# The selective scan of a two-layer network: C spread by DMA into a ring, three PSUM banks for B, and for 4 of 16 states the drive made on GpSimd

## The chip, the cores and the metric

One core of a Trainium2 chip runs the whole program. The metric is the device time of one execution in microseconds (us). Five engines run beside each other, each in its own order, and meet at semaphores: TensorE (PE in the rows), VectorE (DVE), ScalarE (ACT), GpSimd (POOL) and SyncE (SP), which here only issues DMAs. On-chip data lie in SBUF, and in eight PSUM banks of 128 x 512 float32, which GpSimd can't reach.

## The reference

The network adds six stages to x, 4 sequences of 1024 tokens with 256 features: a mixture of experts, attention, a second mixture, a macaron feed-forward block, the selective scan, and the feed-forward block again. Only the scan is changed. It computes

```
A = -exp(A_log)                                  # 256 x 16
delta, B, C = split(norm(x) @ x_proj_w.T, [64, 80])   # 64, 16 and 16 columns
delta = softplus(delta @ dt_proj_w.T + dt_proj_b)     # 256 features
h = exp(delta * A) * h + (delta * x) * B         # per token, 256 x 16 states
y = sum over the 16 states of h * C,  + x * D
```

Here x is the normalized input; y is added to the network's x. In the texts, *decay* is exp(delta * A), *drive* is (delta * x) * B, *du* is delta * x, and *hc* is h * C. Since h starts at zero in each sequence and a chunk is 512 tokens, a sequence is two chunks.

## The kernel before

`scan_mixer` (L1851) takes the 4096 tokens in 8 chunks of 512. Features lie on partitions (two halves of 128, m = 0 and 1), tokens along the free axis. A chunk has 16 states of two halves, so 32 *slots*, s = 2 x state + half. For each slot ScalarE makes the decay (`slot`, L2180) into a ring of four buffers; VectorE multiplies du by B (`drives`, L2019) and runs the recurrence as one scan instruction (`scans`, L2032) into a ring of four h buffers; GpSimd multiplies by C (`hc`, L2115), and TensorE adds hc into `y_ps` with an identity matrix (`collect`, L2276). In even chunks the scan starts from zero, and GpSimd keeps its last column for the next chunk (`state`, L2111); in odd chunks it starts from that column.

B and C of one state are one row each, and every partition needs that row. TensorE spreads it with a matmul against a selecting matrix `pick_bc` (`spread`, L2266 to L2269), from a transposed copy `bcT` whose values are split into three bfloat16 parts. B stays in one of two PSUM banks, where VectorE reads it; the half-1 drive is written over it, the half-0 drive goes to the bank `drive0`. C goes to the bank `c_ps` and ScalarE copies it to SBUF (`c_bc`, L2176).

The next chunk is prepared beside the current one, in steps hung on slot numbers: VectorE's statistics (L1975 to L1984) behind state 1, ScalarE's normalization, TensorE's transposes into the two `misc` banks (`turn_half`, L2231, after slots 7 and 8), the projections `low` and `bc` (L2237, L2243, slots 12 to 14), VectorE's split of B and C into parts (`split_bc`, L1991 to L1999, behind state 8), the projection to delta (`steps`, L2252, slot 17), ScalarE's biases, exponentials and logarithms (slots 23 to 26), and VectorE's `a_delta` (`soft`, L2007, behind states 12 and 13). State 0 of the next chunk is run before the old chunk is ended. Then VectorE makes y + x * D (`out`, L2048), TensorE transposes it (`turn_out`, L2287), and VectorE adds it to x (`add`, L2057), all before state 1. Chunks 0 to 5 run in a loop of two chunks, 6 and 7 are written out.

Every engine's order is the order of the code. A wait holds everything behind it on its engine; the ones the change touches are the scan's wait for hc of four slots earlier, GpSimd's wait for y of four slots earlier, and

```
if n == 8:
    split_bc(c, par)
if n in (12, 13):
    soft(c + 1, 1 - par, n - 12)
```

## Time and profile before

| | |
|---|---|
| Runs shown | 2939.89, 2940.07, 2944.61 us; median 2940.07 |
| Profiled execution | 2944.86 us; its span 2943.1 |
| Busy share of the span | PE 87%, DVE 70%, ACT 50%, POOL 26% |
| The scan | from about 1959 to 2560 us of the span (slices 27 to 35 of 40) |
| Its first drive, and the ends of state 0 of chunks 1 and 7 | 1987.35, 2059.5, 2496.6 us |

The page's second part cuts the span in 40 slices of 73.6 us; a digit is a share in tenths:

```profile
PE   6999988599999998699996999976777777599997
DVE  4656668667777773366664688748888888867775
ACT  3233323166666667133332667645555555356664
POOL 1011000023333333101001122106666666611120
DMA  4212126422222221211210111110000000011012
```

In most of the scan's slices VectorE is the fullest engine at 8 tenths, GpSimd is busier than elsewhere at 6, and the DMA engines move next to nothing. In rows of a timeline the numbers are start, duration, engine, line, operation, output<-inputs, shapes and count; a duration can overlap the next instruction's start, so what an instruction costs in a row of them is the distance from start to start. In brackets stands the idle time before it and what ended it. A float32 matmul of this program shows as two MATMUL rows. A stretch lists for each engine its busy time and (x) instructions, then the granted TensorE clock as a share of 2.4 GHz, the DMA engines' busy share and GB/s.

### The profile page before, as it was taken

The numbers are of one execution on the slowest core, as the hardware profiler recorded it, in microseconds if no ns is written. First come the engines' busy times: TensorE is split into PE (matmuls) and PEld (weight loads), VectorE is DVE, ScalarE is ACT, GpSimd is POOL, SyncE is SP. The second block draws the span as 40 slices with busy tenths as digits, with TensorE's granted clock in tenths as the row PEclk, the third lists the DMA queues.
The fourth block names the chain that finished last, engine by engine and source line by source line (L and its number), as shares of the span: only waits on it lengthen the run. The fifth ranks groups of instructions, "written<-read, shape, count | busy, mean of one in ns | idle before, by whom it ended". The sixth has DMA issues, their size and how long they took to land. (4 is left out here: it accounts for less than half of the span.)

```text
span 2943.1 us, 44702 instructions
## 1 busy us (share of the span) xinstructions
PE 2566.3 (87%) x12888; PEld 1660.0 (56%) x12888; DVE 2070.6 (70%) x4112; ACT 1460.4 (50%) x2742; POOL 771.5 (26%) x734
## 2 busy tenths in 40 slices
PE   6999988599999998699996999976777777599997
PEld 5888855244444443588885777752323233277775
DVE  4656668667777773366664688748888888867775
ACT  3233323166666667133332667645555555356664
POOL 1011000023333333101001122106666666611120
PEclk9999999599999999699998999988988888889999
DMA  4212126422222221211210111110000000011012
GB/s 157 65 51 63 62 72 198 95 67 75 68 70 70 69 73 35 95 62 47 68 59 18 58 58 58 38 31 1 1 0 0 0 0 1 1 58 58 29 58 86
DMA packets 128301, 160.07 MB, mean 54 GB/s; under 512 B 20673, under 2 KB 83073, under 8 KB 127825
## 3 DMA queue, kind: packets, MB, share of 16 engines
q1 hardware_dynamic: 128176, 158.60, 18.2%
q8 instruction: 55, 0.90, 0.1%
q14 instruction: 70, 0.57, 0.1%
HBM read 131.91 MB, written 26.25 MB: 54 GB/s over the span
## 5 line engine op out<-in xcount | busy, mean ns | idle before, releaser
L1676 DVE TENSOR_REDUCE a_max_of<-a_a 128x1 f32<-128x512 f32 (+3 forms) x608 | 382.9, 660 | 135.0 <-PE a_a L1756 80.0
L1604 ACT ACTIVATE a_probs<-a_b 128x512 f32<-128x512 f32 (+3 forms) x768 | 334.8, 498 | 145.8 <-PE a_b L1768 113.8
L2115 POOL TENSOR_TENSOR a_hc<-a_h,a_c_bc 128x512 f32<-128x512 f32 x256 | 324.7, 1272 | 103.0 <-DVE a_h L2032 93.5
L759 DVE SCALAR_TENSOR_TENSOR a_hid<-a_u,a_gelu_b,a_gate_bc 128x512 f32<-128x512 f32 x320 | 237.0, 744 | 123.2 <-ACT a_u L934 98.2
L374 ACT ACTIVATE a_silu<-a_x 128x512 f32<-128x512 f32 x160 | 95.6, 597 | 458.7 <-PE a_x L464 458.7
L2276 PE MATMUL a_y<-a_hc,w_ident 128*128 128x512 f32 x512 | 293.0, 678 | 12.5 <-POOL a_hc L2115 11.6
L233 DVE TENSOR_TENSOR a_prod<-a_silu,a_x 128x512 f32<-128x512 f32 x160 | 110.0, 688 | 234.2 <-PE a_x L470 232.9
L934 ACT ACTIVATE a_u<-a_u,w_f_b 128x512 f32<-128x512 f32 x336 | 220.4, 656 | 105.3 <-PE a_u L1034 103.8
L1752 PE MATMUL a_a<-a_k_stack,a_q_stack 96*128 96x512 bf16 (+3 forms) x768 | 236.0, 346 | 38.1 <-DVE a_k_stack L1723 23.2
L1768 PE MATMUL a_b<-a_q_stack,a_k_stack 99*128 99x512 bf16 (+3 forms) x768 | 199.4, 334 | 12.1 <-ACT a_probs L1604 7.0
L2176 ACT ACTIVATE a_c_bc<-a_c 128x512 f32<-128x512 f32 x128 | 76.3, 596 | 249.4 <-POOL a_hc L2115 173.7
L1558 POOL TENSOR_SCALAR_AFFINE_SELECT a_probs<-a_probs 128x512 f32<-128x512 f32 x128 | 81.6, 638 | 421.6 <-ACT a_probs L1604 421.6
L1034 PE MATMUL a_u<-a_gelu_h_hi,f_w_lo 128*128 128x512 f32 x336 | 182.7, 544 | 10.6 <-DVE a_hid L759 10.0
L483 PE MATMUL a_acc<-f_down_lo,a_hid_hi 128*128 128x256 f32 x640 | 181.1, 283 | 7.3 <-DVE a_hid_lo L244 6.8
L1752 PEld LDWEIGHTS a_a<-a_k_stack,a_q_stack 96*128 96x128 bf16 x768 | 73.1, 99 | 200.1 <-DVE a_max_of L1676 144.0
L483 PE MATMUL a_acc<-f_down_hi,a_hid_hi 128*128 128x256 f32 x640 | 179.7, 281 | 0.0
L483 PE MATMUL a_acc<-f_down_hi,a_hid_lo 128*128 128x256 f32 x640 | 179.2, 280 | 0.0
L767 DVE TENSOR_TENSOR a_hid_lo<-a_hid,a_hid_hi 128x512 fp32r<-128x512 f32 x224 | 177.4, 792 | 2.0 <-ACT a_hid_hi L930 1.4
L2276 PEld LDWEIGHTS a_y<-a_hc,w_ident 128*128 128x128 f32 x512 | 101.7, 215 | 125.8 <-POOL a_hc L2115 90.9
L2180 ACT ACTIVATE a_decay<-a_delta,a_a_neg 128x512 f32<-128x512 f32 x256 | 172.4, 712 | 0.1
L1778 PE MATMUL a_o<-a_probs,a_v_group 128*32 128x512 f32 (+3 forms) x1536 | 164.4, 500 | 1.3 <-POOL a_probs L1558 1.2
L930 ACT ACTIVATE a_hid_hi<-a_hid 128x512 fp32r<-128x512 f32 x224 | 140.3, 626 | 48.9 <-DVE a_hid L759 44.5
(246 smaller groups left out, 6125.8 us busy)
## 6 DMA issues: line engine op xcount, KB each, us to landing
a_gate_bc<-gate_rows SPq DMA_DIRECT2D x288, 256.0 KB, 4.4
qk_parts<-a1i_parts SPq DMA_DIRECT2D x96, 128.0 KB
v_rows<-a1i_v_pad SPq DMA_DIRECT2D x8, 1024.0 KB, 5.3
a_v_group<-v_rows SPq DMA_DIRECT2D x16, 512.0 KB, 4.4
a_inv_wide<-den_rows SPq DMA_DIRECT2D x64, 128.0 KB, 2.6
a_q_stack<-qk_parts SPq DMA_DIRECT2D x32, 192.0 KB, 3.0
a_k_stack<-qk_parts SPq DMA_DIRECT2D x96, 64.0 KB, 3.0
a_k_stack<-qk_parts SPq DMA_DIRECT2D x32, 192.0 KB, 3.2
```

The costliest lines, as they stand in the source:

```text
L483: last = pe.matmul(acc[:, t, :], hs[j][:, r, t * P:(t + 1) * P], w["down"][i][:, u, :], start=(u == 0 and t % 2 == 0 and i == 1), stop=(u ...
L759: dve.scalar_tensor_tensor(out=out, in0=act_out, scalar=gelu_b1[:, u:u + 1], in1=gate_bc[:, e, :], op0=ALU.subtract, op1=ALU.mult).then_in ...
L767: dve.tensor_tensor(hid_lo[:, r, :], hid[:, r, :], hid_hi[:, r, :].bitcast(F32), ALU.subtract).then_inc(s_lo, 1)
L934: act.activation(u_ps[:, u % 3, :], u_ps[:, u % 3, :], ACT.Gelu, bias=w["b1"][:, u:u + 1]).then_inc(s_gelu, 1)
L1034: last = pe.matmul(u_ps[:, u % 3, :], w[weight][:, u, :], h[:, par, :], start=start, stop=stop)
L1604: act.activation(probs[:, j % 2, h, lo:hi], b_ps[:, n % 3, lo % HALF:(hi - 1) % HALF + 1], ACT.Exp, scale=float(T) ** -0.5).then_inc(s_exp, 1)
L1676: dve.tensor_reduce(max_of[:, lo // HALF, heads[0]:heads[-1] + 1, i], a_ps[:, n % 2, 0:len(heads) * (hi - lo)].rearrange("p (h k) -> p h k ...
L1752: last = pe.matmul(a_ps[:, n % 2, at:at + hi - lo], qs[par][0:QK_ROWS, h, i * P:(i + 1) * P], ks[par][0:QK_ROWS, h, lo:hi], start=True, st ...
L1768: pe.matmul(b_ps[:, n % 3, at:at + hi - lo], ks[par][:, h, j * P:(j + 1) * P], qs[par][:, h, lo:hi], start=True, stop=True).then_inc(s_B, 1)
L2115: pool.tensor_tensor(hc[:, s % 4, :], h[:, s % 4, :], c_bc[:, (s // 2) % 2, :], ALU.mult).then_inc(s_hc, 1)
L2180: act.activation(decay[:, s % 4, :], delta[:, par, m, :], ACT.Exp, scale=a_neg[:, m, s // 2:s // 2 + 1]).then_inc(s_decay, 1)
L2276: pe.matmul(y_ps[:, m, :], const["ident"][:, :], hc[:, s % 4, :], start=(s < 2), stop=(s >= SLOTS - 2)).then_inc(s_y, 1)
```

## The change

- **C by DMA.** The projection `low` gets 32 more columns, C and B. ScalarE's copy of it to SBUF, now 96 rows, is stored by SyncE to a buffer `c_rows` in device memory, and each row is read back spread over 128 partitions into a ring of 8 buffers, `c_ring`. The C matmuls, the bank `c_ps` and ScalarE's copies go.
- **Three banks for B.** `b_ps` has three banks (`LEAD`); the selecting matrix and the split have B alone. In the misc banks B's projection now comes before `low`.
- **Four states otherwise.** For states 3, 6, 9 and 12 (`BY_POOL`) B too is spread by DMA (`b_ring`), GpSimd makes the drive in SBUF (`pool_drive`), and ScalarE writes the decay to the PSUM banks that held the drive. VectorE has no drive to make there.
- **The end of a chunk.** x * D enters `y_ps` as a matmul with a diagonal matrix. ScalarE copies y (`keep_y`) behind slot 4 of the next chunk, TensorE transposes it behind slots 4 and 5, VectorE adds it behind states 4 and 5.
- **Preparation.** The steps hang on other slots (below), and the loop is written out: 8 chunks in a row.

```diff
+        RING = 8
+        LEAD = 3
+        BY_POOL = (3, 6, 9, 12)
...
+            for c in range(CHUNKS):
+                sp.wait_ge(s_act, used_act(c - 1 if c else None, LOW))
+                sp.dma_start(c_rows[c % 2], low[RANK:RANK + 2 * STATES, :]).then_inc(s_crow, 16)
+                sp.wait_ge(s_crow, 16 * (c + 1))
+                for n in range(STATES):
+                    i = c * STATES + n
+                    if i >= RING:
+                        sp.wait_ge(s_hc, 4 + 2 * (i - RING) + 2)
+                    sp.dma_start(c_ring[:, i % RING, :], c_rows[c % 2, n].partition_broadcast(P)).then_inc(s_c[i % RING], 16)
+                    if by_pool(i):
+                        q = pool_no(i)
+                        if q >= 2:
+                            sp.wait_ge(s_pdrive, KD * (q - 1))
+                        sp.dma_start(b_ring[:, q % 2, :], c_rows[c % 2, STATES + n].partition_broadcast(P)).then_inc(s_bring[q % 2], 16)
...
 (VectorE)
+                if by_pool(i):
+                    dve.wait_ge(s_pdrive, KD * pool_no(i) + m + 1)
+                    decays, driven = drive(i, m), pool_drive[:, m, :]
+                else:
+                    dve.wait_ge(s_drive, KD * dve_no(i) + m + 1)
+                    decays, driven = decay[:, s % 4, :], drive(i, m)
...
             def state_pair(c, par, n, last=False):
                 scans(c, par, n, 0)
-                drives(c, par, n, 1)
+                if not by_pool(n):
+                    drives(c, par, n, 1)
                 if n + 1 < STATES:
-                    drives(c, par, n + 1, 0)
+                    if not by_pool(n + 1):
+                        drives(c, par, n + 1, 0)
...
                 for n in range(1, STATES):
                     state_pair(c, par, n, last)
+                    if c and n in (4, 5):
+                        add(c - 1, n - 4)
                     if not last:
                         if n == 1:
                             norm_stats(c + 1)
-                        if n == 8:
-                            split_bc(c, par)
-                        if n in (12, 13):
-                            soft(c + 1, 1 - par, n - 12)
+                        if n == 9:
+                            split_b(c)
+                        if n in (13, 14):
+                            soft(c + 1, 1 - par, n - 13)
                 if not last:
                     state_pair(c + 1, 1 - par, 0)
-                out(c, par)
-                add(c, par, last)
...
 (GpSimd)
+            def drive_of(c, par, n, m):
+                i = c * STATES + n
+                q = pool_no(i)
+                if m == 0:
+                    pool.wait_ge(s_bring[q % 2], 16 * (q // 2 + 1))
+                pool.wait_ge(s_du, 2 * c + m + 1)
+                pool.tensor_tensor(pool_drive[:, m, :], du[:, par, m, :], b_ring[:, q % 2, :], ALU.mult).then_inc(s_pdrive, 1)
...
-                    if s in (27, 28) and not last:
-                        dus(c + 1, 1 - par, s - 27)
+                    if s % 2 == 1:
+                        for m in range(KD):
+                            if (s + 5 - 2 * m) // 2 in BY_POOL:
+                                drive_of(c, par, (s + 5 - 2 * m) // 2, m)
+                    if s in (28, 30) and not last:
+                        dus(c + 1, 1 - par, (s - 28) // 2)
...
 (ScalarE)
-                    act.activation(c_bc[:, (s // 2) % 2, :], c_ps[:, :], ACT.Copy).then_inc(s_ck, 1)
+                if by_pool(i):
+                    out = drive(i, m)
+                    act.wait_ge(s_h, 4 + 2 * (i - 1) + 1 if m == 0 else 4 + 2 * (i - LEAD) + 2)
...
+                    if c and s == 4:
+                        keep_y(c - 1)
                     if not last:
                         if s == 10:
                             norm_apply(c + 1)
-                        if s in (15, 16):
-                            keep(c, par, TA + s - 15, xnT[:, 1 - par, s - 15, :])
-                        if s == 19:
-                            keep(c, par, LOW, low[:, :])
-                        if s in (23, 24):
-                            biased(c, par, s - 23)
-                        if s == 25:
+                        if s in (16, 17):
+                            keep(c, TA + s - 16, xnT[:, 1 - par, s - 16, :])
+                        if s == 25:
+                            keep(c, LOW, low[:, :])
+                        if s in (27, 28):
+                            biased(c, s - 27)
+                        if s == 29:
                             exps(c)
-                        if s == 26:
                             logs(c)
-                        if s == 27:
-                            keep(c, par, BCT, bcT[:, 1 - par, :])
+                        if s == 31:
+                            keep(c, BT_, bT[:, 1 - par, :])
...
 (TensorE)
+                    if s % 2 == 0 and s // 2 + LEAD < STATES:
+                        spread(c, s // 2 + LEAD)
+                    if not last and s in (28, 29, 30):
+                        spread(c + 1, s - 28)
                     collect(c, par, s)
+                    if c and s in (4, 5):
+                        turn_out(c - 1, s - 4)
                     if not last:
-                        if s in (7, 8):
-                            turn_half(c, par, s - 7)
-                        if s == 12:
-                            project_low(c, par, 1 - par)
-                        if s in (13, 14):
-                            project_bc(par, 1 - par, (2 * (s - 13), 2 * (s - 13) + 1))
-                        if s == 17:
-                            steps(c, par)
-                        if s == 21:
-                            turn_bc(c, par)
-                turn_out(c, par, last)
+                        if s in (8, 9):
+                            turn_half(c, s - 8)
+                        if s in (14, 15, 16, 17):
+                            project_b(c, 1 - par, s - 14)
+                        if s in (18, 19):
+                            project_low(c, 1 - par, s - 18)
+                        if s in (22, 23):
+                            steps(c, s - 22)
+                        if s == 25:
+                            turn_b(c)
```

VectorE's order behind the statistics of chunk 1, before. A scan is printed as SCALAR_TENSOR_TENSOR; `a4_drive0` is the bank of half 0, `a4_b` a bank of B and of the half-1 drive; a REGISTER_ALU computes a number to wait for.

```order
L2032 SCALAR_TENSOR_TENSOR a4_h<-a4_decay,a4_state,a4_drive0 128x512
L2019 TENSOR_TENSOR a4_b<-a4_du,a4_b 128x512
L2015 REGISTER_ALU
L2016 REGISTER_ALU
L2019 TENSOR_TENSOR a4_drive0<-a4_du,a4_b 128x512
L2024 REGISTER_ALU
L2032 SCALAR_TENSOR_TENSOR a4_h<-a4_decay,a4_state,a4_b 128x512
L2032 SCALAR_TENSOR_TENSOR a4_h<-a4_decay,a4_state,a4_drive0 128x512
L2019 TENSOR_TENSOR a4_b<-a4_du,a4_b 128x512
```

The same place after: states 2, 3 and the first scan of 4.

```order
L2070 SCALAR_TENSOR_TENSOR a4_h<-a4_decay,a4_state,a4_drive0 128x512
L2051 TENSOR_TENSOR a4_b<-a4_du,a4_b 128x512
L2070 SCALAR_TENSOR_TENSOR a4_h<-a4_decay,a4_state,a4_b 128x512
L2070 SCALAR_TENSOR_TENSOR a4_h<-a4_drive0,a4_state,a4_pool_drive 128x512
L2051 TENSOR_TENSOR a4_drive0<-a4_du,a4_b 128x512
L2070 SCALAR_TENSOR_TENSOR a4_h<-a4_b,a4_state,a4_pool_drive 128x512
L2070 SCALAR_TENSOR_TENSOR a4_h<-a4_decay,a4_state,a4_drive0 128x512
L2051 TENSOR_TENSOR a4_b<-a4_du,a4_b 128x512
L2051 TENSOR_TENSOR a4_drive0<-a4_du,a4_b 128x512
```

State 3 has its two scans with no drive of its own between them, its decays come from the PSUM banks and its drive from `a4_pool_drive`; the drive of state 4 stands between them.

TensorE's order around the transposes of the next chunk's input (`a4_xn`), before:

```order
L2275 REGISTER_ALU
L2276 MATMUL a4_y<-a4_hc,w_ident 128x512
L2225 REGISTER_ALU
L2229 ISA
L2231 MATMUL a4_misc0<-w_ident,a4_xn 128x128 x4
L2266 ISA
L2267 MATMUL a4_b<-a4_bcT,a4_pick_bc 128x512
L2268 REGISTER_ALU
L2269 MATMUL a4_c<-a4_bcT,a4_pick_bc 128x512
L2275 REGISTER_ALU
L2276 MATMUL a4_y<-a4_hc,w_ident 128x512
L2231 MATMUL a4_misc1<-w_ident,a4_xn 128x128 x4
```

After, in chunk 1, from the sums of slots 6 and 7 on:

```order
L2327 MATMUL a4_y<-a4_hc,w_ident 128x512 x2
L2316 MATMUL a4_b<-a4_bT,a4_pick_b 128x512
L2327 MATMUL a4_y<-a4_hc,w_ident 128x512
L2277 MATMUL a4_misc0<-w_ident,a4_xn 128x128 x4
L2327 MATMUL a4_y<-a4_hc,w_ident 128x512
L2277 MATMUL a4_misc1<-w_ident,a4_xn 128x128 x4
L2316 MATMUL a4_b<-a4_bT,a4_pick_b 128x512
L2327 MATMUL a4_y<-a4_hc,w_ident 128x512 x4
L2316 MATMUL a4_b<-a4_bT,a4_pick_b 128x512
```

The transposes stand one slot later, behind the sums of slots 8 and 9, and wait for the adds of the old chunk, which VectorE now makes behind states 4 and 5. The C matmuls between the sums are gone.

## Rows read from the trace of the kernel before

**Rows 1.** Busy time by stretch: one even chunk segment; sum of six, 2059.5 to 2496.6

```profile
2130.80:2205.70 74.90, 54.53 (x140) 21.89 (x140) 63.40 (x86) 40.08 (x66) 48.38 (x67) 0.86 0.00 0
...
sum 437.10, PE 317.64 PEld 129.49 DVE 384.17 ACT 243.04 POOL 278.58; mean PE 52.94 PEld 21.58 DVE 64.03 ACT 40.51 POOL 46.43
```

**Rows 2.** Waits of VectorE over those six segments: total us, times, longest

```profile
DVE a_drive L2019 <- PE a_b L2267: 22.6, 12, 4.9
DVE a_delta L2007 <- ACT a_z_log L2168: 10.5, 6, 2.0
```

**Rows 3.** Timeline, VectorE: one state, even then odd chunk (start, us)

```profile
2015.94 1.19 DVE L2032 TENSOR_TENSOR_SCAN a_h<-a_decay,a_drive 128x512 f32<-128x512 f32 x1
...
2019.36 1.19 DVE L2032 TENSOR_TENSOR_SCAN a_h<-a_decay,a_drive 128x512 f32<-128x512 f32 x1
...
2539.59 1.26 DVE L2032 TENSOR_TENSOR_SCAN a_h<-a_decay,a_state,a_drive 128x512 f32<-128x512 f32 x1
2540.77 0.68 DVE L2019 TENSOR_TENSOR a_b<-a_du,a_b 128x512 f32<-128x512 f32 x1
...
2541.94 1.28 DVE L2032 TENSOR_TENSOR_SCAN a_h<-a_decay,a_state,a_b 128x512 f32<-128x512 f32 x1
2543.13 1.26 DVE L2032 TENSOR_TENSOR_SCAN a_h<-a_decay,a_state,a_drive 128x512 f32<-128x512 f32 x1
```

**Rows 4.** Timeline: statistics and split on VectorE, GpSimd beside the cast

```profile
1994.94 1.38 DVE L1975 BATCH_NORM_STATS2 a_stats<-x 128x6 f32 x4
...
1997.07 1.22 DVE L2032 TENSOR_TENSOR_SCAN a_h<-a_decay,a_drive 128x512 f32<-128x512 f32 x1
...
2025.23 0.29 DVE L1991 CAST a_bc_parts<-a_misc 128x128 bf16<-128x128 f32 x1
...
2025.47 1.26 POOL L2115 TENSOR_TENSOR a_hc<-a_h,a_c_bc 128x512 f32<-128x512 f32 x1
...
2025.88 0.94 DVE L1995 CAST a_bc_parts<-a_bc_rest 128x128 bf16<-128x128 f32 x1
...
2027.66 1.22 DVE L2032 TENSOR_TENSOR_SCAN a_h<-a_decay,a_drive 128x512 f32<-128x512 f32 x1 [0.26 <-DVE a_bc_parts L1999]
```

**Rows 5.** Timeline, GpSimd: beside a_delta, back to back, state copy

```profile
2119.46 1.63 POOL L2115 TENSOR_TENSOR a_hc<-a_h,a_c_bc 128x512 f32<-128x512 f32 x1 [0.95 <-DVE a_h L2032]
...
2124.73 3.72 POOL L2115 TENSOR_TENSOR a_hc<-a_h,a_c_bc 128x512 f32<-128x512 f32 x3
2128.62 0.19 POOL L2111 TENSOR_TENSOR a_state<-a_h,w_one 128x1 f32<-128x1 f32 x1 [0.17 <-DVE a_h L2032]
```

**Rows 6.** Timeline, TensorE: the sum over states at either clock

```profile
2103.46 2.02 PE L2276 MATMUL a_y<-a_hc,w_ident 128*128 128x512 f32 x4
...
2140.73 0.61 PE L2267 MATMUL a_b<-a_bcT,a_pick_bc 96*128 96x512 bf16 x1 [3.45 <-DVE a_h L2032]
...
2141.56 3.62 PE L2276 MATMUL a_y<-a_hc,w_ident 128*128 128x512 f32 x4
```

**Rows 7.** Timeline, ScalarE: exponentials to the next decay

```profile
2110.74 1.15 ACT L2162 ACTIVATE a_z_exp<-a_z_abs 128x512 f32<-128x512 f32 x2
...
2116.94 0.72 ACT L2180 ACTIVATE a_decay<-a_delta,a_a_neg 128x512 f32<-128x512 f32 x1
```

**Rows 8.** Timeline: the first drive

```profile
1984.44 2.88 POOL L2103 TENSOR_TENSOR a_du<-a_delta,a_xnT 128x512 f32<-128x512 f32 x2 [20.10 <-DVE a_delta L2007]
...
1987.35 0.69 DVE L2019 TENSOR_TENSOR a_drive<-a_du,a_b 128x512 f32<-128x512 f32 x1 [2.38 <-POOL a_du L2103]
```

**Rows 9.** Timeline, VectorE: last scan and last add

```profile
2552.10 1.28 DVE L2032 TENSOR_TENSOR_SCAN a_h<-a_decay,a_state,a_b 128x512 f32<-128x512 f32 x1
...
2558.10 1.29 DVE L2057 TENSOR_TENSOR x<-a_misc,x 128x512 f32<-128x512 f32 x2 [0.75 <-PE a_misc L2287]
```

**Rows 10.** DMA issues of another stage: count, KB each, us to landing

```profile
a_gate_bc<-gate_rows SPq DMA_DIRECT2D x288, 256.0 KB, 4.4
```

**Rows 11.** Busy time by stretch while several of those land

```profile
2602.00:2604.00 2.00, 2.00 (x8) 1.66 (x7) 1.61 (x4) 1.59 (x3) 0.00 (x0) 0.55 0.95 367
```


## What the change does to the time: the prediction

> **What bounds the kernel now.** I read the page first for the place: the scan runs from about 1959 to 2563 of the 2943.1 us span, and the change touches nothing else. The busy time by stretch comes next. A segment here is the stretch between two ends of state 0 of a chunk (the point where `a_y_out` starts, 2059.5 for chunk 1, 2496.6 for chunk 7). Six segments last 437.1 us, 72.85 each; VectorE is busy for 64.0 of that, TensorE 52.9, GpSimd 46.4, ScalarE 40.5 [rows 1]. So VectorE bounds the scan, and 8.8 us of each segment are its waits. The table of waits names the largest: 22.6 us for a spread B (3.8 a segment), 10.5 us for `a_z_log` (1.75 a segment) [rows 2]. The timeline then gives the price of a state from start to start, which is what counts where instructions overlap: 3.42 us in an even chunk (scans from zero) and 3.54 in an odd one (scans from a kept state). Two drives take 1.17 of it, so two scans take 2.25 or 2.37 [rows 3].
>
> **VectorE's own work after.** A slot is one scan: s = 2 x state + half. Per segment, odd chunk: 16 x 2.37 = 37.9 for scans; 12 states keep their drives, 24 x 0.585 = 14.0 (was 32, 18.7); statistics 2.1 and the split 2.4 [rows 4], which with half the columns I take as 2.0; two `a_delta` and two adds at the price of a drive, 0.6 each, 2.4; the two `a_y_out` go. Sum 58.4. Even chunk: 16 x 2.25 = 36.0, sum 56.5. Mean 57.5 against 64.0: 6.5 us less work a segment.
>
> **GpSimd's work after.** Products follow each other at 3.72 / 3 = 1.24 us, a state copy adds 0.17 [rows 5]. 32 `hc`, 8 drives, 2 `du` and 1.2 for `rstd` and shift give 42 x 1.24 + 1.2 = 53.3 odd, 58.7 even with 32 copies. That is close under VectorE in an even chunk, so I charge 0.4 there for its lag: scan s waits for `hc` of slot s-4, which leaves about 5 us from the end of a scan to the end of its product, of which 1.35 are used.
>
> **TensorE's work after.** It is busy 52.9 us a segment now; 20 spreads go (16 of C, 4 of B; two take 0.83 at the low clock [rows 6], so about 0.2 each at the full one), and two D products come at 1.0, the price of a sum (2.02 for two [rows 6]): about 51. It is no bound by its total. It is one by its order, in two places.
>
> *Stall at the split.* Count from the end of scan 11. The transposes of the next chunk's input stand after sum 8 and wait for both adds of the old chunk; the second add now stands behind state 5, so TensorE idles from about -4.1 to +0.65. From there it owes nine sums (9 to 17), and, estimated by their columns against a sum's, two half transposes (1.2), three B spreads (0.7) and four quarter projections (1.0): 12 us at full clock. After an idle of 3.45 us this trace shows 3.62 us for two sums in place of 2.02 [rows 6], the 1.2 GHz level. I let 5 us of work run so, 2.5 us more: 15.4. VectorE reaches the split at 12.9 (scan 19: 8 scans, 5 drives, one add). Stall 2.6. Without the low clock it would be GpSimd's `hc` of slot 17 (12.4, plus the sum and projection, 13.8) and 0.9.
>
> *Stall at `a_delta`.* Count from the end of scan 22. GpSimd first ends the drive of state 12 (its second half stands behind `hc` 21), so `hc` 22 is there at 2.6; sum 22, dt product 0, sum 23, dt product 1 at 1.0 each: 6.6; ScalarE biases it (two passes, priced as the two exponentials, 1.2 [rows 7]), makes decay 29, both exponentials, loads the table, and makes the first logarithm. From the exponentials to the next decay the trace has 6.2 us, of which 1.1 is a C copy and a decay between them [rows 7], so 5.1; the first logarithm is there after 3.1. Sum 6.7 + 1.2 + 0.6 + 3.1 = 11.6. VectorE asks at 8.2 (state 13 done). Stall 3.4, against 1.75 now: the exponentials begin four slots later than before.
>
> The waits for B (3.8) and for the output transposes go: three banks put each spread a state earlier, the adds wait for something long done, and the D term is a matrix product. The next chunk's first spread waits for `a_bT`, copied 9 us after the exponentials begin; VectorE needs it about 1 us later, so it is hidden with little to spare.
>
> **ScalarE.** It loses 16 C copies and gains two copies of y: 40.5 - 9.6 + 1.2 = 32 us of work at 0.6 a copy. Its decays for the four states go into PSUM and may start only when the half-0 scan of the state before has ended: 1.75 us ahead of need, for 0.1 + 0.7 of work. Hidden.
>
> **Transfers.** SyncE issues 20 broadcasts of 256 KB a chunk, C eight states (28 us) ahead. The same shape lands in 4.4 us elsewhere [rows 10], and several together run at 367 GB/s [rows 11], while 20 in a segment ask for 82. Hidden; the first of a chunk leaves about 14 us before it is needed.
>
> **Unknown prices.** The trace shows no scan with its decay in PSUM and its drive in SBUF; one of each kind is what scans read today, so I take no difference. The dearest neighbour is a VectorE cast that ran 0.94 us, ending as GpSimd's product beside it ended [rows 4]; 0.7 more on each of 8 scans would be 5.6 a segment. The gain could be no more than the 0.02 between the two scan halves. The Trainium skill's page "SBUF — State Buffer" (section "Who interferes with whom") says VectorE with two SBUF inputs blocks a GpSimd instruction that reads SBUF, and one with a single SBUF input does not. The trace agrees: `hc` took 1.63 us beside `a_delta`, which reads both inputs from SBUF [rows 5]. By that rule the new scans cost nothing extra; had the decay stayed in SBUF, it would be 5.6 again.
>
> **The sum.** Segment: odd 58.4 + 6.0 = 64.4, even 56.5 + 6.0 + 0.4 = 62.9, mean 63.7; 72.85 - 63.7 = 9.1, six times 55. First part (first drive at 1987.35 to 2059.5, 72.15): 17 states and 27 drives, 38.4 + 15.8, with 5.3 for preparation 59.5, stalls 1.0 (no adds yet) and 3.4: 63.9, saves 8.2. The first drive needs only the first `du` (1.24 us after 1984.44 rather than 2.9 [rows 8]): 1.5. Last part (2496.6 to 2559.4, 62.8): 15 x 2.37 + 21 x 0.585 + adds 1.2 + a tail of 5.4 (now 6.0 from the last scan's end to the last add's [rows 9]) = 54.5, saves 8.3. Together 73. The profiled execution took 2944.9, which gives 2872; the median of the runs is 4.8 lower, so I predict 2868.
>
> **The clock.** In the even segment shown the granted clock is 0.86 [rows 1]. The skill's page "TensorE: Matmul & The Clock Gate" (section "HAM oscillation") says a gap in front of a burst makes the burst start at the low clock, each time round. It speaks against the late adds: with it the split stalls 2.6, without it 0.9, which over seven splits is 12 us, a time of 2856.
>
> **Rivals.**
> 1. *GpSimd becomes the bound.* Its queue runs dry in VectorE's stalls, and then it can't catch up: 58.7 us of work plus the some 9 us of both stalls and their restart in an even chunk, about 68 a segment, 4.3 more over seven: 2898. For it: 8 drives more, all before slot 22, where half the preparation hangs. Against: 53.3 in odd chunks.
> 2. *The stalls are hidden.* My chain at `a_delta` stacks every wait; if TensorE keeps 2.4 GHz and GpSimd isn't behind, VectorE runs at its 57.5 a segment: 6.1 x 7 = 43 more saved, 2825.
> 3. *C comes too slowly (the slower side).* All C now hangs on one queue. If its 20 transfers a chunk went one after another at 4.4 us, a segment would be 88 us, 15 more than now: 8 x 15, 3060. It decides from 72.85 / 20 = 3.6 us per transfer. Against: the 367 GB/s above is 0.7 us per transfer.
> 4. *Nothing gained*: the 6.5 us of work come back as waits of VectorE for GpSimd or TensorE (15 us a segment); 2940.
>
> **Chances.** Forecast (2850 to 2888) 0.52; rival 1 (2888 to 2915) 0.22; rival 2 (2820 to 2850) 0.15; rival 4 0.05; rival 3 or another way to be slower 0.06. A measurement of this kernel tells 0.2%, 6 us, from no change. Faster 0.90, same 0.04, slower 0.06. Range 2834 to 2912: it cuts half of rival 2 and the two last cases, and takes in most of the 5.6 a segment of the unknown scan (2868 + 45 = 2913).
>
> **What would show it.** Right: segments of 62 to 65 us; VectorE busy 57 to 58 of them; no wait for a spread B over 1 us in total per segment; waits at the first cast of the split (2 to 3 us, released by TensorE's projection) and at the first `a_delta` (about 3.4, by `a_z_log`); GpSimd busy 53 and 59; scans on PSUM decay at 1.2 to 1.3 us; broadcasts landing in 3 to 6 us, with GpSimd never waiting for one. Wrong: `hc` waiting for a DMA, scans waiting for `hc` or `a_pool_drive` in most states, a mean granted clock under 0.8 in the scan, or scans of the four states over 1.5 us.

## The result and the profile after

The changed kernel takes 2907.99 us (median of 4 runs, 2903.51 to 2908.37) against 2940.76 us for the kernel before in the same comparison (4 runs): a ratio of 0.9878, 95% interval 0.9865 to 0.9891. The gain is 33 us; the forecast was 72. The sign was right and the time lies in the range, but it is at its upper end, and more than half of the expected gain is missing.

First the page of the changed kernel, two lines of its second part, busy tenths in 40 slices of 72.65 us; the scan fills the slices 28 to 35, the first of them in part:

```profile
DVE  4666658677777775266665677866988898768775
POOL 1011000022333333110110212205887788812120
```

VectorE is at 8 or 9 tenths through the scan (slices 29 to 34), so it still bounds it, with more than a tenth of waits left. GpSimd went from 6 tenths to 7 or 8. The busy time of the six segments of [rows 1], from the end of state 0 of chunk 1 to that of chunk 7 (columns: stretch, length, then PE, PEld, DVE, ACT, POOL busy with instructions, granted clock, DMA share, GB/s):

```profile
2061.70:2127.60 65.90, 51.57 (x124) 20.37 (x123) 60.25 (x77) 33.36 (x53) 53.75 (x45) 0.87 0.28 82
2127.60:2198.40 70.80, 57.11 (x124) 21.20 (x124) 59.67 (x76) 33.64 (x52) 57.78 (x75) 0.81 0.27 75
...
2401.70:2468.90 67.20, 53.34 (x127) 20.96 (x126) 59.69 (x76) 33.81 (x54) 57.78 (x75) 0.87 0.25 79
sum 407.20, PE 322.34 PEld 124.69 DVE 359.55 ACT 201.82 POOL 334.71; mean PE 53.72 PEld 20.78 DVE 59.92 ACT 33.64 POOL 55.78
```

A segment is 67.9 us on average (72.85 before; forecast 63.7). The rows shown are chunk 1, an odd one, and chunks 2 and 6, two of the three even ones, and they are the first hint: the odd one is 65.9 and close to its forecast of 64.4; chunk 2, forecast as the shorter at 62.9, is 70.8 (so is chunk 4), with a granted clock of 0.81; chunk 6, with the same work, is 67.2 at 0.87. VectorE is busy 59.9 us (forecast 57.5), GpSimd 53.8 and 57.8 (53.3 and 58.7), ScalarE 33.6 (32).

Where VectorE waits, over the whole of the changed kernel (total us, times, longest), the lines that answer to [rows 2]:

```profile
DVE a_delta L2038 <- ACT a_z_log L2217: 48.2, 8, 11.7
DVE a_b_parts L2022 <- PE a_misc L2284: 22.0, 8, 9.4
```

One of the eight times belongs to the preparation ahead of the scan (11.7 and 9.4). The other seven at `a_delta`, in chunks 0 to 6, are 5.3, 3.9, 7.9, 3.8, 7.9, 3.5 and 4.3 us: 5.2 on average where 3.4 was forecast. The seven at the split are 3.0, 0.6, 2.1, 0.6, 2.1, 2.0 and 2.1: 1.8 where 2.6 was forecast. No wait for a spread B is left.

The longest wait, that of chunk 2, read from the timelines (start, duration, engine, line, operation; in brackets the idle time before it and what ended it). TensorE first:

```profile
2164.14 1.02 PE L2327 MATMUL a_y<-a_hc,w_ident 128*128 128x512 f32 x2
...
2169.21 0.39 PE L2316 MATMUL a_b<-a_bT,a_pick_b 48*128 48x512 bf16 x1 [3.20 <-DVE a_h L2070]
...
2173.30 2.08 PE L2327 MATMUL a_y<-a_hc,w_ident 128*128 128x512 f32 x2
2175.30 2.07 PE L2298 MATMUL a_misc<-a_low,w_sc_dt_w 64*128 64x512 f32 x2
2177.30 2.07 PE L2327 MATMUL a_y<-a_hc,w_ident 128*128 128x512 f32 x2
2179.31 2.07 PE L2298 MATMUL a_misc<-a_low,w_sc_dt_w 64*128 64x512 f32 x2
```

A sum at 2164.14 takes 1.02 us. Then TensorE idles for 3.20 us, waiting for VectorE's scan, and some 4 us later the same sum takes 2.08: the 1.2 GHz level in place of 2.4. Sum, dt product (the projection to delta), sum, dt product, which the forecast took at 1.0 each, take 8 us. ScalarE's logarithm is behind them, and VectorE behind that:

```profile
2186.47 0.69 DVE L2038 SCALAR_TENSOR_TENSOR a_delta<-a_z,a_z_log 128x512 f32<-128x512 f32 x1 [7.90 <-ACT a_z_log L2217]
```

The same place in chunk 1 has the dt products at full clock, and a wait of 3.85 us, near the forecast's 3.4. So has chunk 6, although its idle time is the 3.20 us of chunk 2; its wait is 4.25 us:

```profile
2102.05 0.39 PE L2316 MATMUL a_b<-a_bT,a_pick_b 48*128 48x512 bf16 x1 [2.85 <-DVE a_h L2070]
...
2107.31 1.12 PE L2298 MATMUL a_misc<-a_low,w_sc_dt_w 64*128 64x512 f32 x2
...
2443.31 0.39 PE L2316 MATMUL a_b<-a_bT,a_pick_b 48*128 48x512 bf16 x1 [3.20 <-DVE a_h L2070]
...
2448.60 1.12 PE L2298 MATMUL a_misc<-a_low,w_sc_dt_w 64*128 64x512 f32 x2
```

In chunk 6 the clock falls too, but it is back sooner: the granted clock is 0.50 from 2445 to 2447 us and 0.99 from 2447 to 2449, while in chunk 2 it is 0.50 from 2171 to 2183. In chunk 0, behind 3.19 us of idling, the dt products take 1.12 as well. So the low level reached them in chunks 2 and 4 alone.

What kept VectorE from the scan that TensorE waited for is the split just before. VectorE and GpSimd at that place in chunk 2:

```profile
2162.47 0.23 DVE L2022 CAST a_b_parts<-a_misc 128x64 bf16<-128x64 f32 x1 [2.12 <-PE a_misc L2284]
2162.73 0.23 DVE L2024 TENSOR_TENSOR a_b_rest<-a_misc,a_b_parts 128x64 f32<-128x64 f32 x1
2162.99 1.92 DVE L2026 CAST a_b_parts<-a_b_rest 128x64 bf16<-128x64 f32 x1
2164.93 0.23 DVE L2028 TENSOR_TENSOR a_b_rest<-a_b_rest,a_b_parts 128x64 f32<-128x64 f32 x1
2165.19 0.20 DVE L2030 CAST a_b_parts<-a_b_rest 128x64 bf16<-128x64 f32 x1
...
2162.36 1.27 POOL L2155 TENSOR_TENSOR a_hc<-a_h,a_c_ring 128x512 f32<-128x512 f32 x1
2163.58 1.27 POOL L2142 TENSOR_TENSOR a_pool_drive<-a_du,a_b_ring 128x512 f32<-128x512 f32 x1
```

Three casts of the same 128 x 64 values: 0.23 us from PSUM, 1.92 from SBUF while GpSimd makes two products without a break (2162.36 to 2164.85), 0.20 from SBUF once GpSimd is idle. The 1.92 ends where GpSimd's products end. It stands in the row as busy time, not as a wait. The Trainium skill's page "SBUF — State Buffer", section "Who interferes with whom", has this rule: a copy, a cast or a tensor-scalar operation of VectorE can enter a mode that takes the port pair shared with GpSimd, and whoever comes second is blocked for the whole instruction. The trace agrees (1.92 against 0.20), and the prediction had used only the other half of that section, the one on two SBUF inputs.

### The profile page after: what moved, and what is told of

Read it like the earlier page. It is cut to its first block and busy times, and to the rows that moved or that the text cites. A ratio compares the mean times of both kernels' runs of the same rounds, so it can differ in the third digit from the quotient of the medians.

```text
span 2906.0 us, 43030 instructions
## 1 busy us (share of the span) xinstructions
PE 2577.0 (89%) x12760; PEld 1653.2 (57%) x12760; DVE 2036.8 (70%) x4034; ACT 1408.2 (48%) x2628; POOL 846.5 (29%) x798
## 5 line engine op out<-in xcount | busy, mean ns | idle before, releaser
L2327 PE MATMUL a_y<-a_hc,w_ident 128*128 128x512 f32 x512 | 317.6, 723 | 25.1 <-POOL a_hc L2155 23.8
L2155 POOL TENSOR_TENSOR a_hc<-a_h,a_c_ring 128x512 f32<-128x512 f32 x256 | 324.6, 1278 | 41.6 <-DVE a_h L2070 37.8
L2327 PEld LDWEIGHTS a_y<-a_hc,w_ident 128*128 128x128 f32 x512 | 95.6, 219 | 138.8 <-POOL a_hc L2155 84.1
L875 POOL TENSOR_TENSOR a_rstd<-a_var_eps,w_minus_half 128x4 f32<-128x4 f32 x16 | 16.3, 1017 | 520.2 <-DVE a_var_eps L687 520.0
L2229 ACT ACTIVATE a_decay<-a_delta,a_a_neg 128x512 f32<-128x512 f32 x192 | 133.2, 715 | 60.1 <-DVE a_h L2070 53.7
```

Source lines behind the costliest of these rows:

```text
L2155: pool.tensor_tensor(hc[:, s % 4, :], h[:, s % 4, :], c_ring[:, i % RING, :], ALU.mult).then_inc(s_hc, 1)
L2327: pe.matmul(y_ps[:, m, :], const["ident"][:, :], hc[:, s % 4, :], start=False, stop=(s >= SLOTS - 2)).then_inc(s_y, 1)
```

## The experiments

Twelve experiments ran, in four sets, each beside the kernel before on the same chip. "Scan" below is the time from the start of the first scan to the end of the last, in the profiled execution: 565.3 us before (1988.08 to 2553.4), 529.5 after (1989.94 to 2519.4). It is a better yardstick than the whole time where a few microseconds matter, because the start of the first scan lay anywhere from 1982.7 to 1993.6 us in kernels whose stages ahead of it are the same.

| Kernel | Median us | Ratio to before, interval | Scan us |
|---|---|---|---|
| after | 2907.99 | 0.9878, 0.9865 to 0.9891 | 529.5 |
| e1_warm | 2899.82 | 0.9839, 0.9821 to 0.9857 | 519.1 |
| e2_shift | 2920.67 | 0.9908, 0.9890 to 0.9927 | 538.7 |
| e3_nolock | 2890.56 | 0.9816, 0.9795 to 0.9836 | 508.0 |
| e4_nopool | 2896.98 | 0.9839, 0.9817 to 0.9862 | 522.9 |
| e5_unrolled (of before) | 2935.40 | 0.9974, 0.9963 to 0.9984 | 557.5 |
| e6_late | 2873.51 | 0.9769, 0.9756 to 0.9782 | 498.0 |
| e7_nolock_nopool | 2894.99 | 0.9843, 0.9830 to 0.9856 | 516.0 |
| e8_late_nopool | 2877.48 | 0.9783, 0.9770 to 0.9796 | 499.6 |
| e9_late_only | 2888.21 | 0.9810, 0.9792 to 0.9828 | 511.7 |
| e10_five | 2877.88 | 0.9778, 0.9762 to 0.9795 | 495.4 |
| e11_two | 2881.61 | 0.9796, 0.9778 to 0.9814 | 496.3 |
| e12_again (e6 once more) | 2870.13 | 0.9766, 0.9753 to 0.9779 | 493.8 |

### Is the long wait the clock? (e1_warm)

```
 project_low(c, 1 - par, s - 18)
+if s == 19:
+    pe.wait_ge(s_dve, used_b(c))
+    for _ in range(3):
+        pe.matmul(bank(c, DT0)[:, :], ident, xnT[:, 1 - par, 0, :], start=True, stop=True)
```

> Three float32 matmuls of 512 columns (identity times the next chunk's input) are added on TensorE behind the second half of the low projection (slot 19), into the misc bank that is free then; their result is used by nobody. Theory 1, the clock: the wait of VectorE at the first a_delta is 7.9 us in chunks 2 and 4 (3.4 forecast, 3.5 to 3.9 in odd chunks) because TensorE idles about 3 us there and then makes two sums and two delta products at the 1.2 GHz level, 8 us in place of 4. Work added in the gap keeps it at 2.4 GHz: the wait falls to about 4 in the even chunks, some 4 us each in three chunks and 1 to 2 in chunk 0, 10 to 14 us in all, about 2896. Theory 2, the order: the wait comes from where the chain stands (GpSimd's drive before hc of slot 22, the products behind sums 22 and 23); more work on TensorE then changes nothing or costs up to 2 us a chunk, 2908 to 2920.

Measured: the scan is 10.4 us shorter. TensorE at the same place of chunk 2, with the three dummy products at line 2359:

```profile
2167.81 2.74 PE L2359 MATMUL a_misc<-a_xnT,w_ident 128*128 128x512 f32 x6
2171.17 0.39 PE L2316 MATMUL a_b<-a_bT,a_pick_b 48*128 48x512 bf16 x1 [0.63 <-DVE a_h L2070]
...
2176.31 1.12 PE L2298 MATMUL a_misc<-a_low,w_sc_dt_w 64*128 64x512 f32 x2
```

The idle time is 0.63 us in place of 3.20, the granted clock from 2168 to 2182 us is 1.00 in place of 0.59, the dt products take 1.12 in place of 2.07, and the waits at `a_delta` are 4.1, 3.5, 4.1, 3.5, 4.1, 3.4 and 4.1 us: each 7.9 became 4.1. Work added to an engine that was idle there made the kernel faster. The clock is the cause of what lay above some 4 us; the 3.4 to 4.1 that stay have another. That the gap has to be filled for it is not shown: chunk 6 of the changed kernel has the gap and not the long wait.

### What does the port cost, and does it cause the idle time? (e3_nolock)

The split's two remainders go to unused columns of the PSUM bank in place of SBUF, so that every cast of the split reads PSUM:

```
-dve.tensor_tensor(b_rest[:, 0, :, :], whole, b_parts[:, :, 0:STATES], ALU.subtract)
-dve.tensor_copy(b_parts[:, :, STATES:2 * STATES], b_rest[:, 0, :, :])
+rest = [bank(beside, BP)[:, k * CT * STATES:(k + 1) * CT * STATES].rearrange(...) for k in (1, 2)]
+dve.tensor_tensor(rest[0], whole, b_parts[:, :, 0:STATES], ALU.subtract)
+dve.tensor_copy(b_parts[:, :, STATES:2 * STATES], rest[0])
...                                  # the second remainder likewise, in rest[1]
```

> The split keeps its two remainders in free columns of the same PSUM bank in place of SBUF, so none of its five instructions on VectorE reads SBUF twice or casts from SBUF to SBUF; the count that frees the bank comes with the last cast. Theory 3, the shared port: the second cast takes 1.22 us and the subtraction behind it 0.56 in place of 0.2 each because they wait for GpSimd's products; in PSUM the split takes about 1.3 us in every chunk, 1.4 us less on average, 10 us over 7 chunks, 2898; where TensorE's idle gap behind the low projection gets shorter by as much, the low clock goes too and the first a_delta of chunks 2 and 4 waits 4 in place of 7.9: 2888. Rival: what the split gives back is waited for at a_delta, since TensorE's and ScalarE's chain is what ends last there: 2906 to 2908.

Measured: the scan is 21.4 us shorter, and the time 2890.6 is near the 2888 of theory 3 with the clock's part in it. The casts and differences of seven splits in the changed kernel (columns: line, engine, operation, shapes, count, busy us, mean ns, idle before):

```profile
L2026 DVE CAST a_b_parts<-a_b_rest 128x64 bf16<-128x64 f32 x7 | 9.3, 1322 | 0.2
L2028 DVE TENSOR_TENSOR a_b_rest<-a_b_rest,a_b_parts 128x64 f32<-128x64 f32 x7 | 3.6, 510 | 0.2
```

and the same two steps with the remainders in PSUM:

```profile
L2027 DVE CAST a_b_parts<-a_misc 128x64 bf16<-128x64 f32 x7 | 1.6, 224 | 0.2
L2029 DVE TENSOR_TENSOR a_misc<-a_misc,a_b_parts 128x64 f32<-128x64 f32 x7 | 1.6, 232 | 0.2
```

12.9 us became 3.2: 9.7 of the 21.4 are the blocked instructions themselves. Another 9.4 are the waits at `a_delta`, again 4.1, 3.8, 4.1, 3.4, 4.1, 3.5 and 4.1: TensorE's idle time in chunk 2 is 1.55 us in place of 3.20, and the dt products take 1.12 in every chunk. The waits at the split give 1.5. So a cast of 128 x 64 values, blocked for 1.7 us, makes TensorE idle for 1.65 us more, and where the low clock then reaches the dt products, that comes back on VectorE as 3.8 us more. A short gap makes this rare and doesn't rule it out: in the seven runs with the remainders in PSUM the dt products were at the low level in one chunk of 49 (in e6, behind 1.80 us of idling), in the changed kernel in two of seven.

### Can the block of ScalarE simply start earlier? (e2_shift)

The copy of the low projection, the two biases and the exponentials and logarithms stand three slots earlier on ScalarE, the dt products two slots earlier on TensorE:

```
-if s == 25: keep(c, LOW, low[:, :])
-if s in (27, 28): biased(c, s - 27)
-if s == 29: exps(c); logs(c)
-if s == 31: keep(c, BT_, ...)
+if s == 22: keep(c, LOW, low[:, :])
+if s in (24, 25): biased(c, s - 24)
+if s == 26: exps(c); logs(c)
+if s == 29: keep(c, BT_, ...)
...
-if s in (22, 23): steps(c, s - 22)
-if s == 25: turn_b(c)
+if s in (20, 21): steps(c, s - 20)
+if s == 23: turn_b(c)
```

> ScalarE's copy of low stands behind slot 22 in place of 25, TensorE's delta products behind sums 20 and 21 in place of 22 and 23, the biases behind 24 and 25, exponentials and logarithms behind 26, the transpose of B behind sum 23 and its copy behind slot 29: two to three slots earlier, a_delta where it was. Theory 2, the order: the first a_delta waits 5.2 us a segment on average, and a chain that begins two slots (about 3.5 us) earlier takes 3 to 3.5 of it away in each of 7 chunks, 21 to 25 us: about 2885, with a_delta still waiting 4 us in chunks 2 and 4 if they stay at the low clock. Theory 1, the clock: the products now stand in TensorE's idle gap behind the low projection, so the clock stays high too, the wait goes to under 1 us in every chunk, 33 to 36 us: 2872 to 2876. Rival: GpSimd takes over as the bound in even chunks (57.8 us busy of 70.8) and scans wait for hc; the gain stops at 15 us, 2893.

Measured: all seven waits at `a_delta` are gone, and the scan is 9.2 us longer than in the changed kernel, where both theories and the rival had a gain. Waits of VectorE in the six segments of this kernel:

```profile
DVE a_h L2070 <- issue: 22.7, 8, 3.3
DVE a_h L2070 <- ACT a_decay L2229: 11.2, 4, 2.8
```

and ScalarE in one of them, chunk 2:

```profile
2184.34 0.72 ACT L2229 ACTIVATE a_decay<-a_delta,a_a_neg 128x512 f32<-128x512 f32 x1
2184.95 1.14 ACT L2211 ACTIVATE a_z_exp<-a_z_abs 128x512 f32<-128x512 f32 x2
2186.11 1.28 ACT L2217 ACT_TABLE_LOAD   x1
2187.40 1.33 ACT L2217 ACTIVATE a_z_log<-a_z_exp,w_one 128x512 f32<-128x512 f32 x2
2188.76 1.28 ACT L2229 ACT_TABLE_LOAD   x1
2190.05 1.94 ACT L2229 ACTIVATE a_decay<-a_delta,a_a_neg 128x512 f32<-128x512 f32 x3
```

The block from the exponentials to the second table load is 5.1 us long (2184.95 to 2190.05), and no decay is made in it. VectorE stopped twice here, 2.8 us for the decay of 2184.34 and 3.3 for that of 2190.05 (put down to "issue": it started at 2190.86, as the decay was done).

The two stops have different causes. The decay of 2184.34 stood behind a late bias, for which ScalarE had waited 2.15 us: the dt products now stand right behind TensorE's idle gap, and in six of the seven chunks one or both took 2.07 us. Theory 1 had expected them to keep the clock there. Only in chunk 3 did both take 1.12; there the first stop is gone and the segment is 65.8 us, as in the changed kernel, with 3.25 us of wait for the decay behind the block. The second stop is the block: wherever it is put, VectorE meets it, in the logarithm that is in it or in the decays behind it. This is what is left where the clock is full. The longer scan, by contrast, lies in chunks in which the products met the low level.

### Letting VectorE run through the block (e6_late, e9_late_only, e12_again)

When the block begins, two decays are ready that VectorE has not used (slots 28 and 29), but the order asks for `a_delta` ahead of them. One edit, on top of the remainders in PSUM (e6) or alone (e9):

```
-if n in (13, 14):
-    soft(c + 1, 1 - par, n - 13)
+if n == 14:
+    soft(c + 1, 1 - par, 0)
+    soft(c + 1, 1 - par, 1)
```

> The changed kernel with the split's remainders in PSUM (the last set's third kernel, 2890.6 us) and with both halves of the next chunk's a_delta made on VectorE after state 14 instead of after states 13 and 14. Theory A: ScalarE's block (the two a_z_exp, a table load, the two a_z_log, a table load, 5.1 us) stands ahead of the decays of the slots 30 and 31, while the decays of the slots 28 and 29 are done before it; VectorE now scans those two (3.6 us with their drives) while the block runs, then takes a_delta without waiting and waits some 1.5 to 2 us for the decay of slot 30. So of the 4.1 and 3.4 us of wait in a segment some 1.5 to 2 go, 11 us in seven: 2880. Rival: the products that GpSimd makes of a_delta come later by a state, and the next chunk's first drive waits for them: the wait only moves there, as it moved when the block was put earlier, and the time is 2887 to 2895.

Measured: the scan is 10.1 us shorter than with the remainders in PSUM alone, 31.5 shorter than in the changed kernel. The whole time is 2873.5, against the 2880 of theory A; 8 us of its 17 us gain on e3 are an earlier start of the scan (1983.4 against 1991.8). VectorE at the block:

```profile
2167.98 1.21 DVE L2071 TENSOR_TENSOR_SCAN a_h<-a_decay,a_b 128x512 f32<-128x512 f32 x1
2169.87 1.30 DVE L2039 SCALAR_TENSOR_TENSOR a_delta<-a_z,a_z_log 128x512 f32<-128x512 f32 x2 [0.69 <-ACT a_z_log L2219]
2172.51 1.22 DVE L2071 TENSOR_TENSOR_SCAN a_h<-a_decay,a_drive 128x512 f32<-128x512 f32 x1 [1.33 <-ACT a_decay L2231]
```

0.69 for the logarithm and 1.33 for the decay behind the block: 2.0 in place of 4.1, the "1.5 to 2" of theory A. The rival's wait for GpSimd's product of `a_delta` did not appear: the product, begun at 2170.64, was done at 2172.3, and the next chunk's first drive started at 2174.3 without a wait.

> The changed kernel with only one edit: both halves of a_delta made on VectorE after state 14 (the split keeps its remainders in SBUF). Theory A: the two edits add up, the later a_delta shortens each wait by what it did with the remainders in PSUM, and the low clock at the two delta products in even chunks is partly covered too, since VectorE has 3.6 us of scans and drives more before it asks: the scan, 529.5 us long from its first scan to its last in the changed kernel, takes 529.5 - 7 x (1.5 to 3.5) = 505 to 519. Rival: the late first logarithm of the even chunks (7.9 us of wait) is so late that the decay of slot 30 comes late by the same amount, and only the 1.5 us of the odd chunks are gained in each segment: 519 and more.

Measured: scan 511.7, 17.8 us less than the changed kernel, from the one line alone, inside theory A's range. The segments of chunks 2 and 4 are 66.0 in place of 70.9, that of chunk 6 66.0 in place of 67.3, the odd ones 63.8 in place of 65.8 to 66.4. The large gain in chunks 2 and 4 is not two more scans that cover slow products, as theory A had it: behind the same idle time of 3.21 us their dt products took 1.12 here, and those of chunk 0 took 2.07. So the edit itself is worth some 1.3 to 2.6 us a segment, and some 3 more in each of these two chunks came from where the low level happened to fall. The casts of the split still wait for GpSimd here, and that is what e6 takes away on top.

> The best kernel (remainders in PSUM, a_delta after state 14, four states on GpSimd), unchanged, once more. In the profiles the first scan starts between 1982.7 and 1993.6 us although the stages ahead of the scan are the same in all kernels, and this kernel's start was among the earliest (1983.4), the one with drives of two states on GpSimd among the latest (1990.3), which is most of the 8 us between their times. Theory A: the start belongs to the execution or the chip, not to the kernel; this time it is anywhere in 1983 to 1993, the scan is again 498 us within 2, and the time is 2873 to 2883. Rival: it belongs to the program: start 1983 to 1985 and 2873.5 us within 3.

Measured: first scan at 1987.8 in place of 1983.4, scan 493.8, time 2870.1. The start belongs to the execution, as theory A says. But the scan moved by 4.2 us, more than the 2 expected: in e6 the segment of chunk 1 was 66.2 us with a granted clock of 0.81, here it is 62.3 with 0.88, and the others differ by at most 0.8. TensorE in that chunk of e6:

```profile
2089.45 0.39 PE L2318 MATMUL a_b<-a_bT,a_pick_b 48*128 48x512 bf16 x1 [1.80 <-DVE a_h L2071]
...
2095.25 2.07 PE L2300 MATMUL a_misc<-a_low,w_sc_dt_w 64*128 64x512 f32 x2
```

In e12, the same program, the idle time there is 1.80 us too and the dt product takes 1.12. The low level can come or stay away in one and the same kernel, and it is worth 4 us a chunk. So between kernels of this kind scans that differ by under some 4 us in one profile each are the same. The second run confirms the gain: both are 2.3% faster than before, and by their ratios to before (0.9769 and 0.9766 against 0.9878) 1.1% faster than the changed kernel.

### What are GpSimd's drives worth? (e4_nopool, e7_nolock_nopool, e8_late_nopool, e10_five, e11_two)

One line each, `BY_POOL = (3, 6, 9, 12)` replaced by `()`, by `(3, 6, 9, 12, 15)` or by `(3, 9)`; e7 has the remainders in PSUM as well, e8, e10 and e11 also the later `a_delta`.

> BY_POOL is empty: VectorE makes the drives of all 16 states, TensorE spreads B for all, everything else is as in the changed kernel (C by DMA, three banks, D as a matmul, late adds, written-out loop). By work alone VectorE has 8 drives more a segment, 4.7 us, less 0.3 per state that waited on its own scan's completion and less 1 to 2 of waits for the port: +2 to +3 us a segment, 2925 to 2930. If GpSimd's 8 products a chunk are what delays the chain to a_delta and blocks the port (theories 2 and 3), the wait there falls from 5.2 to 3 and the price of four states on GpSimd is nearly what they bring: 2905 to 2912.

> The changed kernel with the split's remainders in PSUM and with no state's drive on GpSimd (all sixteen on VectorE). Theory A: without the port waits VectorE's own work in a segment is about 57 us with the four states on GpSimd and 57 + 8 x 0.59 = 61.7 us without, while the waits at a_delta and the split shrink by some 1 us, so this is slower than the remainders in PSUM alone (2890.6) by about 3 us in a segment, 20 to 27 us in all: 2911 to 2918. Rival: the drives made on GpSimd bring nothing for VectorE (their waits on GpSimd, 0.3 us a state and more, and the later decays eat the 4.7 us): then it is 2885 to 2895, since all drives on VectorE with the port waits was 2897.0 and the port waits are then few.

> The changed kernel with the split's remainders in PSUM, both halves of a_delta made after state 14, and no state's drive on GpSimd. It tells whether the later a_delta needs the room that GpSimd's drives make. Theory A: the wait for ScalarE's block shrinks by 1 to 2 us in each of seven segments from that of the same kernel with a_delta after states 13 and 14: 7 to 14 us less than that one. Rival: with every drive on VectorE the decays are not late and a_delta's wait is only 2.9 us, which moves to the next decay: no difference over 3 us.

> The best kernel so far (remainders in PSUM, a_delta after state 14) with five states of sixteen whose drive GpSimd makes, state 15 added. VectorE loses 2 x 0.59 us of work in a chunk and GpSimd gets 2 x 1.24 us more: some 57 and 61 us in an even chunk, of a segment that takes 63.4. Theory A: GpSimd is not yet the bound but its product of a_delta and its hc come later in the same place; the gain of 1.2 is given back: the scan stays within 4 us of 498.0 us. Rival: VectorE still bounds and the full 8 x 1.2 = 9 us come off: 489. Other rival: GpSimd becomes the bound at the chunk's end and every segment grows by 1 to 3 us: 505 to 520.

> The best kernel so far with GpSimd's drives in two states (3 and 9) instead of four. VectorE gets 4 x 0.59 = 2.3 us more a chunk. Theory A: what a state's drive on GpSimd brings VectorE is what it takes off it, so the scan grows by 8 x 2.3 = 19 us less what the shorter waits give back; with no such state it was 499.6 us against 498.0 with four, so the true value of the four is only 0.2 us a segment, and with two the scan is 496 to 500. Rival: the middle is better than both ends, since GpSimd then has room in even chunks (54 us) while VectorE has lost some of its work: 488 to 494.

Measured, all drives on VectorE: without the other edits the scan is 6.6 us *shorter* than in the changed kernel (522.9 against 529.5); with the remainders in PSUM 8.0 us longer (516.0 against 508.0); with both edits 499.6 against 498.0 and 493.8. Five states give 495.4, two 496.3, both within what a repetition moved. The drives on GpSimd were a main part of the change, and as it stood they did not pay.

The time of e4, 2897, lies below both of its forecasts. The port is the reason that the rows show: without GpSimd's drives the middle cast, the second difference, `a_var_eps` and `a_minus_mean` take 4.0, 1.6, 1.1 and 1.2 us over seven preparations, 7.9 in all, where the changed kernel has 22.1. Some 4 us of the 6.6 are the clock's, since the low level met the dt products in one chunk here (behind 1.40 us of idling) and in two there. For e7 theory A's price, 20 to 27 us, was far too high; the time is in the range of its rival. e8 against e7 is the later `a_delta` alone: the scan is 16.4 us shorter, more than the 7 to 14 of theory A, so it doesn't need the room that GpSimd's drives make. For e10 and e11 theory A's flat time held (within 4 us of 498.0; 496 to 500).

Their price can be read in the rows of a state whose drive GpSimd makes, here state 6 of an odd chunk of the changed kernel, on VectorE:

```profile
2089.95 0.68 DVE L2051 TENSOR_TENSOR a_b<-a_du,a_b 128x512 f32<-128x512 f32 x1
2090.66 1.28 DVE L2070 TENSOR_TENSOR_SCAN a_h<-a_decay,a_state,a_b 128x512 f32<-128x512 f32 x1
2091.86 1.26 DVE L2070 TENSOR_TENSOR_SCAN a_h<-a_drive,a_state,a_pool_drive 128x512 f32<-128x512 f32 x1
2093.22 0.70 DVE L2051 TENSOR_TENSOR a_drive<-a_du,a_b 128x512 f32<-128x512 f32 x1
2093.82 1.28 DVE L2070 TENSOR_TENSOR_SCAN a_h<-a_b,a_state,a_pool_drive 128x512 f32<-128x512 f32 x1
```

The scan with its decay in a PSUM bank lasts as long as any other (1.26, 1.28). But the next drive writes the bank that this scan has read, so it starts 1.36 us after the scan's start where 1.17 is usual [rows 3]; and the drive ahead of the scan of 2090.66 has nothing beside it, so that takes 0.71 rather than 0.59. That is 0.3 a state, 1.2 a segment: the four states take 8 x 0.585 = 4.7 us of drives off VectorE and give 1.2 back. In the runs with the remainders in PSUM, VectorE is busy 58.4 us of a segment with them (e3) and 61.8 without (e7: 381.2 of 407 us, segments of 66.0): 3.4 more, as 4.7 less 1.2 says. But the segment is only 1.2 longer, because a VectorE that comes later waits less: 2.9 in place of 3.8 at `a_delta` and 0.8 in place of 1.3 at the split.

### How much of the gain is the loop? (e5_unrolled)

The change also writes the loop over pairs of chunks out. The kernel before with only that:

```
-with dve.Fori(0, CHUNKS // 2 - 1) as pair:
+for pair in range(CHUNKS // 2 - 1):
...                                  # the same on GpSimd, ScalarE and TensorE
```

> The kernel before, with its loop over three pairs of chunks written out on all four engines and nothing else changed. In the trace of before the three segments that the loop's end falls into take 74.9 us, and the same segment outside the loop, the last, 71.1. Theory A: the loop's way back costs those 3.6 us each time, so this runs about 11 us faster than before (0.996 of it), and of the 33 us that the change brought, about a third is the loop's and not the change's only if the changed kernel has lost its loop. Rival: the 3.6 us are the parity of the chunk (a start from a kept state) and not the loop; then the time is that of before within 3 us and all segments keep their lengths.

Measured: 0.9974, 6.7 us less, scan 7.8 us shorter. The expectation counted three segments with the loop's end in them; the loop runs three times and so turns back twice, in the segments of chunks 2 and 4. These took 74.9 us each before and take 71.1 and 71.7 here: 3.8 and 3.2 less, theory A's size, 7 us in all. Before, each has a wait of VectorE for a decay behind the adds (2.45 and 2.53 us) that no other segment has, and it is gone here. The third long segment of before, 73.6 in chunk 5, has no end of the loop in it. It is 3.3 us shorter here, while chunks 1 and 6 grew by 1.9 and 1.7: in these three the wait for B ahead of the split went from 4.9 to 1.9, 2.0 to 4.8 and 2.3 to 3.9 us. About 7 of the 33 us of the result come from the loop and have nothing to do with C, B or GpSimd. The forecast's segment was built up from instructions and so had no loop in it; as a saving it was never named.

## Why the prediction was wrong

By its own sum, against the profiled execution (span 2906.0, forecast 2870):

| Term | Forecast | Measured | Miss |
|---|---|---|---|
| First drive | 1985.9 | 1989.2 | 3.4 |
| First part, to the end of state 0 of chunk 1 | 63.9 | 72.5 | 8.6 |
| Six segments | 382.2 | 407.2 | 25.0 |
| Last part | 54.5 | 55.7 | 1.2 |
| Stages behind the scan | 383.7 | 381.4 | -2.3 |

And the 25.0 of the six segments: waits at `a_delta` 31.2 against 20.4, 10.8 more; waits at the split 9.6 against 15.6, 6.0 less; VectorE's busy time 359.6 against 345, 14.6 more; small waits 6.8 against 1.2, 5.6 more.

**VectorE's own work, the step that failed first.** The split was taken at 2.0 and the statistics at 2.1 us, free of GpSimd. Measured over seven preparations, the middle cast took 9.3 us and not 1.4, the second difference 3.6 and not 1.6, `a_var_eps` and `a_minus_mean` (128 x 4 values) 5.7 and 3.5 and not 1.1 and 1.2. That is 17 us, 2.4 for each preparation. The prediction had the row: a cast that ran 0.94 us "ending as GpSimd's product beside it ended" [rows 4]. It took it as a bound for the new scans, which it doesn't touch, and not as the price of the casts themselves when GpSimd's queue, busy 46 us a segment then, would be busy 56. Removing the split's share gave 21.4 us with its consequences (e3), and without GpSimd's drives three of the four took what the prediction had for them (e4).

**The stall at `a_delta`, 3.4, the step that failed second.** Its chain follows the rows link by link, and is right in size where the dt products have the full clock: 3.5 to 4.3 in chunks 1, 3, 5 and 6, 3.4 to 4.1 in e1 and in e3. It took sum and dt products at 1.0. In chunks 2 and 4 they took 2.07, after 3.20 us of idling, and these two chunks make 9.0 of the 10.8 us. The prediction had looked for the low clock at one place, the split, where an idle time stood ahead of a row at half speed [rows 6]; it didn't ask the same at the next wait of TensorE, which its own stall at the split creates. Behind the split TensorE has delivered everything and can only wait for VectorE. The Trainium skill's page "TensorE: Matmul & The Clock Gate", section "HAM oscillation", tells of a kernel in which an idle gap ahead of each burst of matmuls makes the burst start at the low clock, each time round. The trace agrees for the start of the burst (0.50 behind the gap in chunk 2 and in chunk 6), one place later than where it was applied; how far into the burst the low level reached differed from chunk to chunk.

**The stall at the split, 2.6,** was 3.0 us in chunk 0, 2.1 in chunks 2, 4 and 6, and 0.6, 0.6 and 2.0 in the odd ones. The size came out near on average, but not by the forecast's mechanism in every chunk. The forecast put it down to the low clock behind the late adds. In chunk 2 TensorE idles there for 1.55 us, and the sums just ahead of B's projection take 1.12, the full level; two of them wait for GpSimd's product first (0.82 and 0.81 us). That is the chain which the prediction priced at 0.9 for the case without the low clock. Chunk 0 has no late adds and the longest wait, and that wait is gone without GpSimd's drives (e4, e7). In chunk 1 TensorE idles for 2.90 us, the next sum takes 1.91, and the wait is 0.6: the mechanism of the forecast, but smaller.

**The first part.** It was forecast with 1.0 and 3.4 of waits and had 3.0 and 5.3; 2.9 more went when the split's port was freed (e3: 65.4 from the end of state 0 of chunk 0, 68.3 in the changed kernel). **The first drive** does start after one product of `a_du` (1.67 us after GpSimd's start, not 2.9), the 1.2 us expected. But the preparation ahead is now longer: TensorE makes B's projection of 16 products (3.6 us) ahead of the low one, so the delta products start at 1978.03 in place of 1975.35, of which 1.1 is the later start of the stage.

**What held.** The scans with decay in PSUM and drive in SBUF cost nothing extra: 1.20 to 1.28 us, as all others. Transfers are hidden: a broadcast of C lands in 3.2 us and one of B in 4.0 (medians), GpSimd never waits for one, and the DMA share is 0.27 at 80 GB/s; rival 3, C too slow, is out. The waits for B and for the output transposes are gone. ScalarE (33.6 for 32), GpSimd (55.8 for 56.0) and the last part (55.7 for 54.5, its tail 5.2 for 5.4) were sized right. **Rival 1**, GpSimd as the bound (2898), is out as a mechanism though nearest in time: GpSimd's busy time is as forecast, and the scans wait for its products 0.2 us in all. It does its harm by the port, and in part by a late product at the split. **Rival 2**, the stalls hidden, was called 2825; the two edits that hide most of them (e6, e12) reach 2870 to 2874, since VectorE is busy for 58.5 us a segment and waits for 2 at the block and 1 to 2 at the split.

That e6 and e12 take what was predicted for the changed kernel (2868) is partly chance: their waits are shorter than the forecast allowed, and their remaining port waits (6.9 us over seven preparations for the two operations of 128 x 4) are longer.

Open: what decides how long the low level lasts. It is not the length of the idle time alone, nor whether the chunk is odd or even: behind 3.20 us the dt products took 2.07 in chunks 2 and 4 and 1.12 in chunk 6, and behind 1.80 us they took 2.07 in e6 and 1.12 in e12. The forecast could not have had these chunks from its rows; what it could have had is a charge for the risk. Not tried: the last 6.9 us of port waits, at `a_var_eps` and `a_minus_mean`; and the block without its table loads. The Trainium skill's page "ScalarE: Activation LUTs", section "Rules for kernel authors", names a table set that holds both exponential and logarithm; no run here shows it, and the 2.6 us of the two loads stood in every run.

## What to carry to other kernels

When work moves to GpSimd, reprice every small VectorE cast and tensor-scalar operation that reads and writes SBUF: it now waits for GpSimd's current instructions, the wait stands in the profile as busy time, and an intermediate in PSUM avoids it. A wait for an operation that switches ScalarE's tables is a wait for the whole block; moving the block moves the wait, and what helps is to let the waiting engine first use up what was made ahead of it. After each wait that a change puts on VectorE, ask whether TensorE idles behind it, and price TensorE's next products at both clock levels: here it was 4 us a chunk or nothing. And before an edit's gain is put down to its mechanism, look whether the low level fell on the same chunks in both traces.

## What the runs showed of the hardware

- A VectorE cast of 128 x 64 values, SBUF to SBUF, takes 0.20 us beside an idle GpSimd and up to 1.92 beside products of GpSimd that follow each other without a break: it waits for two of them, not one. From PSUM it is 0.23 at the same place. Even 128 x 4 values wait: 1.31 for `a_var_eps` in place of 0.16.
- Three dummy products of TensorE that fill 2.7 us of a 3.2 us gap bring 10 us over seven chunks; the granted clock of that stretch in chunk 2 is 1.00 with them and 0.59 without.
- The same idle time of TensorE, at the same place, was followed by products at 1.12 us and by products at 2.07: 3.20 us in chunks 6 and 2 of one execution, 1.80 us in two runs of one program.
- ScalarE's way from exponential to logarithm and back costs 5.1 us for four activations of 128 x 512 (2.5 us of work): two table loads at 1.28 each.
- A scan of 128 x 512 takes 1.20 to 1.28 us whether its decay lies in SBUF and its drive in PSUM or the other way round.
